# The second projection group of each head pair, moved to the pair change ahead of the last key block's turning

### Which function is being tuned?

```python
h = _ln(x, ln1_g, ln1_b)
q = jnp.einsum('btd,hds->bhts', h, Wq)
k = jnp.einsum('btd,hds->bhts', h, Wk)
v = jnp.einsum('btd,hds->bhts', h, Wv)
scores = jnp.einsum('bhts,bhus->bhtu', q, k) * d ** (-0.5)
scores = jnp.where(causal, scores, -jnp.inf)
att = jax.nn.softmax(scores, axis=-1)
out = jnp.einsum('bhtu,bhus->bhts', att, v)
```

### What was edited?

The second group of the next pair (g = 1) moves from the step with i % 5 == 1 to that with i % 5 == 0. On TensorE the group of a step is now issued before `turn_last` and no longer behind it. On ScalarE the high part of the last key block is taken behind the two normalizing instructions. `QK_LATE` is read by all three engines, so the copies out of bank 6 move by a step as well. The last two pair changes (i = 25 and 30) have no projection group.

```diff
-QK_LATE = {4: 0, 1: 1, 2: 2, 3: 3}
+QK_LATE = {4: 0, 0: 1, 2: 2, 3: 3}
...
                 if 1 <= i <= STEPS:
                     turned(2 * i - 2)
                     turned(2 * i - 1)
-                    if i % C == 0:
-                        a.wait_ge(s_tr5, i // C)
-                        hi(pT_last(pT[0], i // C - 1), last_turned(i // C - 1), s_trh5)
                 if i < STEPS and i % C < SHORT:
                     normed(2 * i)
                     normed(2 * i + 1)
+                if 1 <= i <= STEPS and i % C == 0:
+                    a.wait_ge(s_tr5, i // C)
+                    hi(pT_last(pT[0], i // C - 1), last_turned(i // C - 1), s_trh5)
...
                 if 1 <= i <= STEPS:
                     turn(2 * i - 2)
                     turn(2 * i - 1)
+                next_pair(i)
                 if i == STEPS:
                     first_block(3)
                 if 1 <= i <= STEPS and i % C == 0:
                     turn_last(i - 1)
-                next_pair(i)
                 if i >= 2:
                     values(i - 2)
```

### What does the profiler show before the change?

How to read it: one execution, slowest core, us unless ns; L and a number is a source line. 1 busy time by engine, 2 the same in 40 slices (tenths; PEclk the granted TensorE clock), 3 DMA queues, 4 the chain that set the end, 5 groups by cost and what they waited for, 6 DMA issues and landing times.

```text
span 886.4 us, 14643 instructions
## 1 busy us (share of the span) xinstructions
PE 846.7 (96%) x5336; PEld 817.1 (92%) x5336; DVE 715.6 (81%) x1095; ACT 552.7 (62%) x785; POOL 78.2 (9%) x85
## 2 busy tenths in 40 slices
PE   6999999989899998999999999999999999999997
PEld 6899999989788887899889999999999999999996
DVE  6999676873577788754888897998989899898985
ACT  4612342353577777613678787888878788787870
POOL 2000000230400000031600000000000000000050
PEclk9999999999999999999999999999999999999997
DMA  7030008153920032530699999999999999999973
GB/s 219 21 108 1 19 9 171 53 156 79 323 101 1 2 107 71 178 89 1 215 370 353 360 349 375 347 364 374 351 376 359 364 371 359 377 352 369 367 259 123
DMA packets 116232, 196.00 MB, mean 221 GB/s; under 512 B 34052, under 2 KB 83420, under 8 KB 116182
## 3 DMA queue, kind: packets, MB, share of 16 engines
q1 hardware_dynamic: 107988, 169.08, 56.4%
q0 software_dynamic: 6368, 24.19, 8.0%
q10 hardware_dynamic: 1826, 2.06, 0.8%
HBM read 177.40 MB, written 17.90 MB: 220 GB/s over the span
## 4 chain that ended last, share of the span: by engine, by line
PE 50%; DVE 24%; DMA 14%; ACT 6%; issue 6%; SPq 0%; DVEq 0%; ACTq 0%
DVE wlo L994 13%; DMA raw<-in_L_ffn_W 12%; PE ps L1486 11%; PE ps L1900 7%; PE ps L1881 7%; PE ps L1663 7%; PE ps L1739 3%; ACT whi L664 2%; PE ps L1567 2%; PE ps L1593 2%; PE ps L1702 2%; PE ps L1717 2%; PE ps L1515 2%; DVE hTT L992 1%; PE ps L1866 1%
## 5 line engine op out<-in xcount | busy, mean ns | idle before, releaser
L994 DVE TENSOR_TENSOR wlo<-raw,whi 128x2304 fp32r<-128x2304 f32 (+1 forms) x150 | 352.7, 2359 | 22.9 <-ACT whi L664 22.6
L664 ACT ACTIVATE whi<-raw 128x2304 fp32r<-128x2304 f32 (+1 forms) x152 | 300.7, 1980 | 79.5 <-DMA raw<-in_L_ffn_W 31.9
L1900 PE MATMUL ps<-whi,hTT 128*128 128x384 f32 x768 | 201.5, 339 | 0.9 <-ACT oh7T L664 0.9
L1900 PEld LDWEIGHTS ps<-whi,hTT 128*128 128x128 f32 x768 | 139.2, 188 | 1.2 <-ACT oh7T L664 1.2
L1881 PE MATMUL ps<-whi,hgh 128*128 128x384 f32 x384 | 133.1, 347 | 1.3 <-DVE hgl L994 1.3
L1881 PE MATMUL ps<-whi,hgl 128*128 128x384 f32 x384 | 129.1, 336 | 0.0
L1900 PE MATMUL ps<-wlo,hTT 128*128 128x384 f32 x384 | 129.0, 336 | 0.0
L1881 PE MATMUL ps<-wlo,hgh 128*128 128x384 f32 x384 | 128.4, 334 | 0.0
L1881 PEld LDWEIGHTS ps<-whi,hgh 128*128 128x128 f32 x384 | 72.2, 188 | 1.5 <-DVE hgl L994 1.5
L1900 PEld LDWEIGHTS ps<-wlo,hTT 128*128 128x128 f32 x384 | 72.3, 188 | 0.0
L1881 PEld LDWEIGHTS ps<-wlo,hgh 128*128 128x128 f32 x384 | 72.3, 188 | 0.0
(11 more groups left out here) (291 smaller groups left out, 1626.2 us busy)
## 6 DMA issues: line engine op xcount, KB each, us to landing
raw<-in_L_ffn_W SPq DMA_DIRECT2D x128, 1152.0 KB, 6.9
hs_d<-bc POOLq DMA_DIRECT2D x13, 384.0 KB, 6.4
raw<-in_L_gnn_W SPq DMA_DIRECT2D x4, 1152.0 KB, 5.8
hs<-hs_d POOLq DMA_DIRECT2D x8, 384.0 KB, 5.5
ys_d<-ysb POOLq DMA_DIRECT2D x7, 384.0 KB, 6.0
raw<-in_L_ffn_Wv SPq DMA_DIRECT2D x6, 384.0 KB, 5.4
raw<-in_L_ffn_Wq SPq DMA_DIRECT2D x12, 192.0 KB, 3.6
raw<-in_L_ffn_Wk SPq DMA_DIRECT2D x12, 192.0 KB, 3.6
```

Source lines behind the costliest of these rows:

```text
L664: act.activation(out_, in_, func).then_inc(s, 1)
L994: dve.tensor_tensor(out_, in_, hi_, ALU.subtract).then_inc(s, 1)
L1900: ins = mm(ps[0:CAP, 4 + half, 0:HB], l, rr, start=k == 0 and j == 0 and jj == 0, stop=k == FCH - 1 and j == JW - 1 and jj == 2)
```

### What were the times without the change?

| | before |
|---|---|
| median of 3 runs | 891.88 us (890.35 to 893.12) |
| the profiled execution | 887.97 us, span 886.4 us, mean TensorE clock 0.992 |
| PE, matmuls | 846.7 us, 96% of the span |
| DVE (VectorE) | 715.6 us, 81% |
| ACT (ScalarE) | 552.7 us, 62% |
| chain that ended last | PE 50%, DVE 24%, DMA 14%, ACT 6%, issue 6% |
| L1663, the projection matmuls | 46.1, 44.2 and 44.2 us for 144 each |

### Did it help?

About level: a run takes 0.32% less time than it did.

| | before | after |
|---|---|---|
| median of 20 runs | 890.45 us (886.15 to 893.12) | 887.04 us (883.98 to 891.99) |
| ratio, 95% interval | | 0.9968 [0.9953, 0.9983] |
| profiled execution | 887.97 us, span 886.4 us | 887.67 us, span 886.1 us |

The medians lie 3.41 us apart; the ratio with its interval, by which the text goes, makes the kernel faster by 0.32%, about 2.85 us of 890.45 (1.5 to 4.2 by the interval). The two profiled executions differ by only 0.3 us: single runs of one kernel lie up to 8 us apart, so the spans of two of them can't weigh an effect of 3 us.

A forecast was written before the change was run, and what follows sets the result against it. TensorE was taken to bound most of a head pair, with a hole at each pair change. From 891.9 us, minus 2.7 gain plus 0.3 loss, it predicted 889.5 us, range 886.8 to 892.6.

The forecast's parts named there:

- The hole is filled at four pair changes, at most 5.1 us in all: TensorE, attention pair changes: 18 projection matmuls fill 1.3 us of waiting at four of five pair windows, at most 5.1 us.
- its other half would be given back a step later: TensorE: the group's other 1.3 us delays the last block's turning, returned one step later, though not all of it stays.
- The fifth pair's opening already waits for VectorE, so the pair ahead of it gains nothing: Ahead of the fifth pair the scores (322.09) wait for VectorE's k0l (until 322.04), so no gain was given.
- The other three pairs gain about 0.9 us each, 2.7 us: Attention loop: the three remaining pairs whose hole is filled gain about 0.9 us each, 2.7 us together.
- ScalarE and VectorE enter the second step no earlier: Exponents, maxima and head copies follow the delayed turning, with 2.6 us less TensorE work in the second step to hide them.
- its way to a slower kernel: Delayed turning holds back maxima and values-bank copies; TensorE waits 1.3 us plus 0.5 us more in four pairs: 893.9 us.
- The first pair costs 0.3 us: First pair: the group makes ScalarE wait for TensorE ahead of the second exponents, charged at 0.3 us.
- a stretch that waits anyway: First pair: the stretch with ScalarE's added wait already waits for ql at 235.32; the charge was 0.3 us.

### Why was the prediction right, and where its terms were off?

What was measured: the kernel went from 890.45 to 887.04 us, ratio 0.9968 [0.9953, 0.9983]. The forecast was 2.4 us faster, and the most likely outcome was said to be a change within 0.3% (0.48, for 0.40 on faster by more). The measured 0.32% lies just past that border, and its interval, 0.17 to 0.47%, has room on both sides of it. **Main cause:** at four of the six pair changes TensorE used to stand idle for about 1.3 us (the hole), waiting for VectorE to clear a bank before it could turn the last key block; 18 projection matmuls that do not need that bank are now issued ahead of the turning and fill that time. With the group moved to the same step but issued behind that turning, the idle time came back (6.8 us in five waits, for 6.7 before and 1.7 after) and the kernel took 1.0057 [1.0037, 1.0077] of the time before. So it is the place ahead of the turning that pays, not the earlier step. The third part of the diff, ScalarE taking the normalizing ahead of the last block's high part, measured 1.0007 [0.9983, 1.0031] alone, and changed no pair's length by more than 0.04 us.

Step by step:

- **The hole is filled at four pair changes, at most 5.1 us in all.** Right. The wait of TensorE ahead of the last block's turning fell from 6.7 us in five times to 1.7 us in one, and that one is a pair change that has no projection group. The group takes 2.6 us, twice the hole; that its other half would be given back a step later was right where nothing else waits, as the second and third pair became shorter by 1.33 and 1.36 us, the whole hole.
- **The fifth pair's opening already waits for VectorE, so the pair ahead of it gains nothing.** Right: that fourth pair took 26.00 us before and 26.02 after. That VectorE is the reason was shown by cutting its low parts of three weight blocks split in that pair: then the change was worth 1.39 us there (25.62 to 24.23, one trace each, where lengths repeat within 0.04 us).
- **The other three pairs gain about 0.9 us each, 2.7 us.** The size was off: pairs 2 and 3 gained 1.33 and 1.36 us, the whole hole, and pair 5 gained 0.65, together 3.34 us. The charge for "ScalarE and VectorE enter the second step no earlier", 0.4 us of each hole, was too high in pairs 2 and 3, where it measured nothing, and too low in pair 5. In pair 5 a part of Wp is split in the very step of the pair change; the copy of the head results out of the single values bank stands behind that split and behind the moved group's copy on both engines, and the next values product waited 0.7 us for it. The prediction had named a wait for that bank as part of its way to a slower kernel; it came up in this pair alone. It is only seen in the traces (of the changed kernel, of the one with the first pair's group back, and of the one with the low parts cut); it was not tested by itself.
- **The first pair costs 0.3 us.** This is the term that was furthest off: it cost 1.06 us (19.45 to 20.51). With the first pair's group back at its old step it took 19.46 us, and the kernel measured 0.9956 [0.9934, 0.9978]. The cause that the prediction named, ScalarE's copy standing ahead of the second exponents, is what the timelines show (the copy was not moved alone), but its size was wrong. The exponents came 2.65 us later relative to the pair's start, as much as the whole group takes, where the prediction had reckoned with a stretch that waits anyway.

The sum of the terms by the trace is 3.34 - 0.02 - 1.06 = 2.26 us; the timed ratio gives 2.85 us (1.5 to 4.2), and the forecast was 2.4 (891.9 to 889.5). The two errors, 0.64 us too little gain and 0.76 us too little loss, nearly cancelled; that the sum came so near is luck, though the mechanism held. The same count by trace gives a gain of 3.3 us with the first pair's group back at its old step (timed 3.9, 2.0 to 5.9) and a loss of 3.1 us with the group behind the turning (timed 5.1, 3.3 to 6.8). The trace's counts are smaller each time, and the last lies below the timed interval; what the rest is stays open.

ScalarE took its list in order here: in the first pair of the changed kernel the last input of its second exponents, VectorE's maxima, was there at about 230.5 us, and they started at 234.24, right behind a copy that had waited 2.23 us for TensorE. The Trainium skill says in "PSUM — Partial Sum Buffer", section "Engine vs sequencer instructions": "ScalarE/VectorE/GpSimdE queues are strict FIFO." For ScalarE the trace agrees. In this kernel a group moved on TensorE moves its copies too, and a copy that must wait holds whatever stands behind it.

### What carries over to other kernels?

Fill an idle stretch of the bottleneck engine with work that waits for nothing there, and put it ahead of the instruction that waits; the same work in the same step, but behind that instruction, was slower than no change at all (ratio 1.0057). Then follow its copies through the other engines: look for work in those queues that could run without them and now stands behind them, as in the first pair here. Where another engine sets a stretch's length, a hole filled in it is only moved to the next wait, so count the stretches one by one; here five pairs gained -1.06, 1.33, 1.36, -0.02 and 0.65 us.

### What was not expected of the hardware?

In the profiled execution of the changed kernel TensorE ran at half clock for a moment in the sixth pair, where the change moves no projection group. The stretches of the kernel after (us, PE, PEld, DVE, ACT and POOL busy, then PEclk, the granted clock, the DMA share and GB/s):

```profile
349.00:351.00 2.00, 0.85 (x8) 0.51 (x4) 1.97 (x6) 1.95 (x8) 0.00 (x0) 1.00 0.35 65
351.00:353.00 2.00, 0.67 (x4) 0.51 (x4) 1.94 (x6) 1.27 (x4) 0.00 (x0) 1.00 0.09 8
353.00:355.00 2.00, 1.57 (x9) 1.57 (x10) 1.85 (x6) 0.95 (x3) 0.00 (x0) 0.72 0.68 165
355.00:357.00 2.00, 2.00 (x11) 1.78 (x12) 0.27 (x1) 0.54 (x2) 0.00 (x0) 0.50 1.05 395
357.00:359.00 2.00, 2.00 (x17) 1.66 (x16) 1.70 (x9) 1.62 (x7) 0.00 (x0) 0.93 1.07 379
```

and the same pair change in the kernel before:

```profile
351.00:353.00 2.00, 0.81 (x5) 0.65 (x6) 1.97 (x6) 1.93 (x8) 0.00 (x0) 1.00 0.22 49
353.00:355.00 2.00, 0.56 (x4) 0.38 (x4) 1.94 (x6) 1.09 (x2) 0.00 (x0) 1.00 0.18 12
355.00:357.00 2.00, 1.77 (x14) 1.68 (x14) 1.60 (x6) 0.96 (x3) 0.00 (x0) 1.00 0.71 230
```

The clock fell from 2.4 to 1.2 GHz (0.50) behind two stretches in which TensorE was busy for only 0.85 and 0.67 us of 2, and 12 values matmuls took 2.48 us where the same 12 took 1.40 before. It was back at 2.4 GHz in the stretch from 357 us on.

The kernel before had nearly the same idle time there (0.81 and 0.56 us busy) and kept the full clock; it fell to 0.90 in the stretch from 410 to 420 us instead, where the changed one stayed at 1.00. The kernel with ScalarE's order alone, whose five pairs took what they took before, was busy for 0.81 and 0.55 us in the same two stretches and did fall, to 0.50 from 355 to 361 us; so did the kernel before with the three low parts cut, which has none of the change (0.50 from 353 to 355 us). So the dip needs neither the moved group nor ScalarE's new order, and TensorE's idle time alone does not tell whether it comes; what decides it stays open. The stretch from 347 to 380 us shows 0.90 or 0.95 in all five experiments.

The changed kernel opened its sixth pair 1.80 us earlier than the kernel before and left the loop only 0.60 us earlier; the other 1.2 us went in the dip, 1.08 us of them in those 12 matmuls. With ScalarE's order alone the sixth pair and the drain behind it took 2.4 us longer than before. Such dips are one reason why two single executions can't be compared by their spans. The Trainium skill ("TensorE: Matmul & The Clock Gate", section "What's actually happening") has it that the throttled state is the default and activity releases it. The idle stretch ahead of the dip and the return under steady matmuls agree, yet the kernel before kept the full clock (1.00) through the same idle time.
